# Attention scores as fp32r products on 64-row halves of the array, with the PSUM banks dealt anew

## The chip, the cores and the metric

One core of one Trainium2 chip runs the whole program. The metric is the device time in microseconds, the median of the runs shown; lower is better.

## The reference, cut to what matters

```python
xn = layernorm(x)                              # x is [2, 2048, 256]
q, k, v = xn @ Wq.T + bq, xn @ Wk.T + bk, xn @ Wv.T + bv      # 16 heads of 16
q, k = apply_rope(q), apply_rope(k)
att = softmax(where(tril, q @ k.T / 4, -inf))
s = (att @ v) @ Wo.T + bo
g = silu(moe_ffn(xn))                          # top 2 of 8 experts, capacity 1024, fallback FFN
out = x + s * g
```

Everything is float32 and is to stay near float32 in accuracy. So a product of q and k is made from parts: q is split into a high part and what remains, and products of parts are summed.

## The kernel before, in words

The program has four stages, one behind the other. `normalise_route_project` (line 86) normalises, routes, and projects q, k and v; `run_experts` (773) is the mixture of experts; `attend` (1060) is the attention, with the mix of the experts' outputs on POOL beside it; `finish` (1525) projects and gates the output.

**Projections.** A turn has four pieces (q and k, two halves of the heads each) of 128 rows by 512 tokens. Per piece ACT adds the bias (534), DVE turns it by the rope into `q` (660 to 667), ACT rounds it to a first bf16 part (`first`, 541), DVE takes the rest (673), ACT rounds that to the second part (`second`, 546), POOL subtracts for the third (513), between its indirect DMAs that send rows to the experts. SP stores the three parts (473) as `qk0`, `qk1`, `qk2`. The normalised rows for the experts lie in `store`, and later the first heads' q and k lie in the same place.

**Heads for attention.** `load_heads` (1018) fills, for one batch and a group of `HG` = 4 heads, tensors `qs` and `ks` of 98 rows: six pairs of parts (`PAIRS`) of 16 rows each, 96 rows (`KS`), so that one matmul of 96 rows sums six products; and two more rows, the parts of minus the row's maximum in `qs` against ones in `ks` (98 rows, `KM`). That is 24 DMAs for q and 6 for k, each into 16 partitions.

**Attention.** For each of 4 head groups and 2 batches (8 groups of work) there are S = 40 steps. A step of the score side, `STEPS`, is a chunk j of 512 queries (columns) by a tile k of 128 keys. Of the 40, 16 lie on the diagonal: they have 512, 384, 256 or 128 columns and a mask, a matmul of `ident_b` (128 by 128, bf16) with `hide_k` added into the same bank (1461). A step of the maxima side, `MAXES`, is a tile of 128 queries by a chunk of 512 keys; again 16 of 40 are diagonal, 128 to 512 columns wide, with a mask `hide_q` (1439). The maxima run LAG = 20 steps ahead of the scores, into the next group where they pass the end, and before the first group there is a head of 20 maxima steps alone.

PE issues per step, in this order (1490 to 1517): maxima of head 0; scores 0 and 1; maxima 1; scores 2 and 3; maxima 2; the values of the step two before; maxima 3. The maxima of a head wait for a free bank of three (`bank_free`, 1423). DVE reduces each bank to one column (1367); after a chunk's last step it negates, PE transposes (1446), DVE splits the result into two bf16 parts (1382, 1383), and SP carries these by two DMAs into the last rows of `qs` (1209), for which PE waits at the first step of the chunk (1498). Scores of two heads fill one of two pairs of banks; ACT takes the exponential of a pair at once, 1024 wide (1332), and PE waits for that before it writes the pair again (1457). The values (1473) are float32 matmuls, 32 columns of the array per head, four heads into one bank `p_y`; ACT copies it out at the end of a chunk (1321). PSUM: 4 banks for scores, 3 for maxima, 1 for values.

SP's order in a group (1237): load of the next group's heads and values, maxima rows of chunk 2, y of chunks 0 and 1, maxima rows of chunk 3, then rows and y in turns. POOL, ACT and DVE keep fixed orders too.

## Time and profile before

| | |
|---|---|
| runs shown | 1591.10, 1600.92, 1600.93 us; median 1600.92 |
| profiled execution, first to last instruction | 1603.7 us (no other time is recorded for it) |
| PE busy | 1412.7 us, 88% |
| DVE busy | 1085.9 us, 68% |
| ACT busy | 809.0 us, 50% |
| POOL busy | 527.5 us, 33% |
| mean granted TensorE clock | 0.928 |
| projections, experts, attention | about 89 to 264, 277 to 569, 572 to 1534 us |

Times are of one execution taken by the profiler. PE is matmuls and PEld weight loads, which overlap; the ends of matmuls are modelled, so starts are the firmer numbers. The clock is the share of 2.4 GHz that was granted.

### The profile page before, as it was taken

The numbers are of one execution on the slowest core, as the hardware profiler recorded it, in microseconds if no ns is written. First come the engines' busy times: TensorE is split into PE (matmuls) and PEld (weight loads), VectorE is DVE, ScalarE is ACT, GpSimd is POOL, SyncE is SP. The second block draws the span as 40 slices with busy tenths as digits, with TensorE's granted clock in tenths as the row PEclk, the third lists the DMA queues.
The fourth block names the chain that finished last, engine by engine and source line by source line (L and its number), as shares of the span: only waits on it lengthen the run. The fifth ranks groups of instructions, "written<-read, shape, count | busy, mean of one in ns | idle before, by whom it ended". The sixth has DMA issues, their size and how long they took to land. (4 is left out here: it accounts for less than half of the span.)

```text
span 1603.7 us, 27331 instructions
## 1 busy us (share of the span) xinstructions
PE 1412.7 (88%) x8850; PEld 766.9 (48%) x8850; DVE 1085.9 (68%) x1961; ACT 809.0 (50%) x1070; POOL 527.5 (33%) x483
## 2 busy tenths in 40 slices
PE   2778884999999949999899999899998998999965
PEld 1457663888888912334333334333333333333244
DVE  7498784444444379878687788688787777878234
ACT  1235553444444301666565566565565665666831
POOL 3746666122111069899899200000000000000013
PEclk9679897999999966999899999999999999999987
DMA  8868886244326257316417206107008008000125
GB/s 284 297 245 270 274 275 231 93 124 135 108 92 91 41 185 109 97 48 105 100 52 112 62 9 87 40 8 103 26 8 120 8 8 124 20 8 25 34 94 203
DMA packets 139405, 174.52 MB, mean 109 GB/s; under 512 B 16593, under 2 KB 105042, under 8 KB 139026
## 3 DMA queue, kind: packets, MB, share of 16 engines
q1 hardware_dynamic: 131602, 151.97, 37.1%
q0 software_dynamic: 7680, 20.98, 4.7%
q8 instruction: 68, 1.11, 0.3%
q14 instruction: 55, 0.45, 0.1%
HBM read 96.88 MB, written 71.57 MB: 105 GB/s over the span
## 5 line engine op out<-in xcount | busy, mean ns | idle before, releaser
L1367 DVE TENSOR_REDUCE tops<-p_m 128x1 f32<-128x512 f32 (+3 forms) x1280 | 704.5, 602 | 175.3 <-PE p_m L1439 84.4
L1332 ACT ACTIVATE probs<-p_s 128x1024 f32<-128x1024 f32 (+3 forms) x640 | 545.3, 896 | 390.0 <-PE p_s L1458 200.6
L1473 PE MATMUL p_y<-probs,vs 128*32 128x512 f32 (+3 forms) x2560 | 300.7, 545 | 0.0
L1436 PE MATMUL p_m<-store 96*128 96x512 bf16 (+3 forms) x640 | 221.8, 379 | 47.0 <-DVE tops L1367 16.9
L1630 POOL TENSOR_TENSOR mix<-mix,x_kept 128x1024 f32<-128x1024 f32 x8 | 18.8, 2346 | 688.0 <-DVE mix L1623 688.0
L1436 PE MATMUL p_m<-ks,qs 96*128 96x512 bf16 (+3 forms) x640 | 209.8, 357 | 18.2 <-DMA qs<-top_part 15.2
L1458 PE MATMUL p_s<-store 98*128 98x512 bf16 (+3 forms) x640 | 182.8, 356 | 0.0
L1458 PE MATMUL p_s<-qs,ks 98*128 98x512 bf16 (+3 forms) x640 | 180.8, 355 | 1.5 <-ACT probs L1332 0.9
L1436 PEld LDWEIGHTS p_m<-store 96*128 96x128 bf16 x640 | 58.1, 99 | 214.8 <-DVE tops L1367 152.7
L1436 PEld LDWEIGHTS p_m<-ks,qs 96*128 96x128 bf16 x640 | 56.6, 98 | 179.4 <-DVE tops L1367 127.7
L952 DVE TENSOR_TENSOR hid_e<-p_eu,gelu_e 128x512 f32<-128x512 f32 x64 | 44.2, 691 | 118.4 <-ACT gelu_e L910 118.4
L1439 PE MATMUL p_m<-hide_q,ident_b 128*128 128x128 bf16 x512 | 115.5, 228 | 0.0
L1461 PE MATMUL p_s<-hide_k,ident_b 128*128 128x128 bf16 x512 | 103.0, 221 | 0.0
L1473 PEld LDWEIGHTS p_y<-probs,vs 128*32 128x32 f32 x2560 | 51.6, 108 | 96.5 <-issue 74.8
L1458 PEld LDWEIGHTS p_s<-qs,ks 98*128 98x128 bf16 x640 | 59.4, 99 | 59.1 <-ACT probs L1332 21.9
L910 ACT ACTIVATE gelu_e<-p_eg 128x512 f32<-128x512 f32 x64 | 38.3, 598 | 96.7 <-PE p_eu L82 96.7
L1458 PEld LDWEIGHTS p_s<-store 98*128 98x128 bf16 x640 | 61.0, 100 | 40.7 <-issue 5.1
L507 POOL DMA_INDIRECT xb<-store,send x64 | 70.8, 1106 | 25.9 <-issue 14.8
L82 PE MATMUL p_d<-w_h,hid_eh 128*128 128x256 f32 x256 | 72.8, 284 | 0.0
L82 PE MATMUL p_d<-w_h,hid_el 128*128 128x256 f32 x256 | 71.7, 280 | 0.0
L82 PE MATMUL p_d<-w_l,hid_eh 128*128 128x256 f32 x256 | 71.7, 280 | 0.0
L1284 POOL DMA_INDIRECT got<-ob,fetch x64 | 64.6, 1009 | 20.4 <-issue 9.7
(215 smaller groups left out, 2263.7 us busy)
## 6 DMA issues: line engine op xcount, KB each, us to landing
qk<-q_part SPq DMA_DIRECT2D x96, 128.0 KB, 2.2
xb<-zeros SPq DMA_DIRECT2D x8, 1024.0 KB, 6.1
v<-v_out SPq DMA_DIRECT2D x8, 1024.0 KB, 4.9
rows<-xb SPq DMA_DIRECT2D x8, 1024.0 KB, 7.4
ob<-e_out SPq DMA_DIRECT2D x8, 1024.0 KB, 5.5
vs<-v SPq DMA_DIRECT2D x8, 1024.0 KB, 17.7
yt<-y SPq DMA_DIRECT2D x32, 256.0 KB, 2.1
store<-qk SPq DMA_DIRECT2D x96, 64.0 KB
```

The source lines that it names most:

```text
L82: mm = pe.matmul(out, weights[a], moving[b], start=first and n == 0, stop=last and n == 2)
L507: nc.gpsimd.indirect_dma_start(a["xb"], bass.IndirectOffsetOnAxis(ap=send[:, k, t:t + 1], axis=0), xr_all[:, t, :], None).then_inc(sent, 16)
L910: s_.activation(gelu[n % 2][:], p_g[n % 2][:], ACT.Gelu).then_inc(gelu_ready, 1)
L952: v.tensor_tensor(hid[n % 2][:], p_u[n % 2][:], gelu[n % 2][:], ALU.mult).then_inc(hid_ready, 1)
L1284: nc.gpsimd.indirect_dma_start(got[k][t % 2][:], None, a["ob"], bass.IndirectOffsetOnAxis(ap=keep["fetch"][:, k, t:t + 1], axis=0)).then_i ...
L1332: s_.activation(probs[s % 3][:, 2 * r:2 * r + 2, 0:w], p_s[r][:, :, 0:w], ACT.Exp).then_inc(p_ready, 1)
L1367: v.tensor_reduce(tops[j % 2][:, h, t % TC, c:c + 1], p_m[unit[0] % MB][:, 0:w], AX.X, ALU.max).then_inc(max_read, 1)
L1436: mm = t_.matmul(out[:, 0:w], qs[bb][0:KS, j, h, (t % TC) * P:(t % TC + 1) * P], ks[bb][0:KS, h, c * CH:c * CH + w], start=True, stop=not ...
L1439: mm = t_.matmul(out[:, w - P:w], ident_b[:], hide_q[:], start=False, stop=True)
L1458: mm = t_.matmul(p_s[r][:, hh, 0:CH - skip], ks[b][:, h, k * P:(k + 1) * P], qs[b][:, j, h, skip:CH], start=True, stop=not diagonal)
L1461: mm = t_.matmul(p_s[r][:, hh, 0:P], ident_b[:], hide_k[:], start=False, stop=True)
L1473: mm = t_.matmul(p_y[h * R:(h + 1) * R, skip:CH], vs[b][:, k, h * R:(h + 1) * R], probs[s % 3][:, h, 0:CH - skip], start=(k == 0), stop=(s ...
```

## The change

q and k are split into two fp32r parts instead of three bf16 ones, and a product is high by high, high by low and low by high: 3 x 16 = 48 rows, 50 with the maxima. Head 2p lies in rows 0 to 49, head 2p + 1 in rows 64 to 113. POOL's third part and ACT's second go, DVE writes the low part, two stores replace three. The masks stay bf16 matmuls of 128 rows. Maxima of two heads go into a pair of banks (two pairs) and DVE reduces both with one instruction. Each head's scores have a single bank of three, and ACT takes the exponential of one head at a time, 512 wide. PE's order in a step is now: maxima pair 0; scores 0, 1, 2; maxima pair 1; score 3; values of two steps before. The load has 12 DMAs, the maxima rows 8 instead of 2. The first heads no longer lie in `store`, and two memsets of ones for them are on DVE at the start of the experts.

```diff
 F4 = F // 4
 KF = F // P
 SLOTS = E * CAP
-PAIRS = ((0, 0), (0, 1), (0, 2), (1, 0), (1, 1), (2, 0))
-KS = len(PAIRS) * HD
+HP = HG // 2
+HALF = P // 2
+Q_PARTS = ("h", "h", "l")
+K_PARTS = ("h", "l", "h")
+KS = len(Q_PARTS) * HD
 KM = KS + 2
 R = 2 * HD
 WW = 2 * KD * F + KF * D
...
-                            sp.wait_ge(q_part_ready[m], piece)
-                            sp.dma_start(a[f"qk{m}"][w, k].rearrange("p (n two) -> p n two", two=2)[:, pairs],
-                                         q_part[m][n % 2][:].rearrange("p (n two) -> p n two", two=2)).then_inc(q_stored[m][n % 2], 16)
+                        sp.wait_ge(high_ready, piece)
+                        sp.dma_start(a["qkh"][w, k][:, tok], q_high[n % 2][:].bitcast(F32)).then_inc(high_stored[n % 2], 16)
+                        sp.wait_ge(low_ready, piece)
+                        sp.dma_start(a["qkl"][w, k][:, tok], q_low[n % 2][:].bitcast(F32)).then_inc(low_stored[n % 2], 16)
...
                     def rest(n):
-                        dve.wait_ge(q_part_ready[0], i * 8 + (4 * u + n + 1 + CREDIT))
-
-                        dve.wait_ge(q_part_ready[2], i * 8 + (4 * u + max(n - 1, 0) + CREDIT))
-                        v.tensor_tensor(q_rest[n % 2][:], q[n % 2][:], q_part[0][n % 2][:],
-                                        ALU.subtract).then_inc(q_rest_ready, 1)
+                        dve.wait_ge(high_ready, i * 8 + (4 * u + n + 1 + CREDIT))
+
+                        dve.wait_ge(low_stored[n % 2], i * (16 * 4) + (16 * (2 * u + n // 2) + CREDIT))
+                        v.tensor_tensor(q_low[n % 2][:], q[n % 2][:], q_high[n % 2][:].bitcast(F32),
+                                        ALU.subtract).then_inc(low_ready, 1)
...
+            for e in range(2):
+                v.memset(keep["heads"][1][e * HALF + R:(e + 1) * HALF].bitcast(F32), 1.0).then_inc(ones_rows, 1)
             for c in range(RC):
...
 
-    for w, dst in enumerate(into):
-        for n, pair in enumerate(PAIRS):
-            src = a[f"qk{pair[w]}"][w].rearrange("k p n -> (k p) n")
+    for w, (dst, parts) in enumerate(zip(into, (Q_PARTS, K_PARTS))):
+        for n, part in enumerate(parts):
+            src = a[f"qk{part}"][w].rearrange("k p n -> (k p) n")
             src = src[bass.ds(i * (HG * HD) + hg * (HG * HD), HG * HD), b * T:(b + 1) * T]
-            src = src.rearrange("(h d) n -> d h n", d=HD)
-            if w == 1:
-                sp.dma_start(dst[n * HD:(n + 1) * HD], src).then_inc(sem, 16)
-            else:
-
-                for c in range(CPB):
-                    sp.dma_start(dst[n * HD:(n + 1) * HD, c], src[:, :, c * CH:(c + 1) * CH]).then_inc(sem, 16)
+            src = src.rearrange("(p e d) n -> e d p n", e=2, d=HD)
+            for e in range(2):
+                first = e * HALF + n * HD
+                sp.dma_start(dst[first:first + HD].bitcast(F32), src[e]).then_inc(sem, 16)
...
         part = [sb(f"part{n}", [P, D]) for n in range(3)]
 
-        p_s = [ps(f"p_s{r}", [P, 2, CH]) for r in range(2)]
-        MB = 3
-        p_m = [ps(f"p_m{r}", [P, CH]) for r in range(MB)]
+        SB, MB = 3, 2
+        p_s = [ps(f"p_s{r}", [P, CH]) for r in range(SB)]
+        p_m = [ps(f"p_m{r}", [P, 2, CH]) for r in range(MB)]
         p_y = ps("p_y", [P, CH])
...
 
-        LOADS = (CPB + 1) * len(PAIRS)
+        LOADS = 2 * (len(Q_PARTS) + len(K_PARTS))
+
+        def half(h):
+
+            return h // 2, h % 2 * HALF
 
...
                 for m in range(2):
-                    sp.dma_start(qs[b][KS + m:KS + m + 1, j].rearrange("o h (t n) -> o (h t) n", t=TC),
-                                 top_part[m][j % 2][:]).then_inc(top_stored[j], 16)
+                    for h in range(HG):
+                        p, top = half(h)
+                        row, first = top + KS + m, (h % 2 * HP + p) * TC
+                        sp.dma_start(qs[b][row:row + 1, p, j * CH:(j + 1) * CH].bitcast(F32).rearrange("o (t n) -> o t n", t=TC),
+                                     top_part[m][j % 2][first:first + TC].bitcast(F32)).then_inc(top_stored[j], 16)
 
             def y_out(i, b, j):
                 sp.wait_ge(y_ready, count(i, b, CPB, j + 1, CREDIT))
...
-                    for r in range(2):
-                        act.wait_ge(s_made, count(i, b, 2 * S, 2 * s + r + 1))
-                        s_.activation(probs[s % 3][:, 2 * r:2 * r + 2, 0:w], p_s[r][:, :, 0:w], ACT.Exp).then_inc(p_ready, 1)
+                    for h in range(HG):
+                        n = HG * s + h
+                        act.wait_ge(s_made, count(i, b, HG * S, n + 1))
+                        s_.activation(probs[s % 3][:, h, 0:w], p_s[n % SB][:, 0:w], ACT.Exp).then_inc(p_ready, 1)
...
+                for p in range(HP):
                     dve.wait_ge(max_made, value(i, b, unit[0] + 1))
-                    v.tensor_reduce(tops[j % 2][:, h, t % TC, c:c + 1], p_m[unit[0] % MB][:, 0:w], AX.X, ALU.max
+                    v.tensor_reduce(tops[j % 2][:, p::HP, t % TC, c], p_m[unit[0] % MB][:, :, 0:w], AX.X, ALU.max
                                     ).then_inc(max_read, 1)
                     unit[0] += 1
...
+            def maxima(i, b, n, bb, p):
 
                 j, t, c = MAXES[n]
                 w = min(CH, (t + 1) * P - c * CH)
                 diagonal = c == j
                 bank_free(i, b)
                 out = p_m[unit[0] % MB]
-                mm = t_.matmul(out[:, 0:w], qs[bb][0:KS, j, h, (t % TC) * P:(t % TC + 1) * P], ks[bb][0:KS, h, c * CH:c * CH + w],
-                               start=True, stop=not diagonal)
+                for e in range(2):
+                    rows = slice(e * HALF, e * HALF + KS)
+                    mm = t_.matmul(out[:, e, 0:w], qs[bb][rows, p, t * P:(t + 1) * P], ks[bb][rows, p, c * CH:c * CH + w],
+                                   start=True, stop=not diagonal)
                 if diagonal:
-                    mm = t_.matmul(out[:, w - P:w], ident_b[:], hide_q[:], start=False, stop=True)
+                    for e in range(2):
+                        mm = t_.matmul(out[:, e, w - P:w], ident_b[:], hide_q[:], start=False, stop=True)
                 mm.then_inc(max_made, 1)
                 unit[0] += 1
 
             def turn(i, b, j, nth):
...
                 j, k = STEPS[s]
-                r, hh = divmod(h, 2)
                 skip = P * max(k - TC * j, 0)
                 diagonal = k >= TC * j
-                if hh == 0:
-
-                    pe.wait_ge(p_ready, count(i, b, 2 * S, 2 * (s - 1) + r + 1 if b or s else 0, CREDIT))
-                mm = t_.matmul(p_s[r][:, hh, 0:CH - skip], ks[b][:, h, k * P:(k + 1) * P],
-                               qs[b][:, j, h, skip:CH], start=True, stop=not diagonal)
+                n = HG * s + h
+                p, top = half(h)
+                rows = slice(top, top + KM)
+
+                pe.wait_ge(p_ready, count(i, b, HG * S, max(n - SB + 1, 0), CREDIT))
+                mm = t_.matmul(p_s[n % SB][:, 0:CH - skip], ks[b][rows, p, k * P:(k + 1) * P],
+                               qs[b][rows, p, j * CH + skip:(j + 1) * CH], start=True, stop=not diagonal)
                 if diagonal:
-                    mm = t_.matmul(p_s[r][:, hh, 0:P], ident_b[:], hide_k[:], start=False, stop=True)
-                if hh == 1:
-                    mm.then_inc(s_made, 1)
+                    mm = t_.matmul(p_s[n % SB][:, 0:P], ident_b[:], hide_k[:], start=False, stop=True)
+                mm.then_inc(s_made, 1)
 
             def values(i, b, s):
                 j, k = STEPS[s]
                 skip = P * max(k - TC * j, 0)
-                pe.wait_ge(p_ready, count(i, b, 2 * S, 2 * s + 2, CREDIT))
+                pe.wait_ge(p_ready, count(i, b, HG * S, HG * (s + 1), CREDIT))
                 if k == 0:
 
...
                     scores(i, b, s, 1)
+                    scores(i, b, s, 2)
                     if leads:
                         maxima(i, b, n, bb, 1)
-                    scores(i, b, s, 2)
                     scores(i, b, s, 3)
-                    if leads:
-                        maxima(i, b, n, bb, 2)
                     if s == 2:
                         pe.wait_ge(v_loaded[b], i * 16 + 16)
                     if s >= 2:
                         values(i, b, s - 2)
-                    if leads:
-                        maxima(i, b, n, bb, 3)
                     if n is not None and turns_at(n, own):
                         j = MAXES[(n - 1) % S][0]
                         turn(i, b, j, count(i, b, CPB, {2: 1, 3: 2, 0: 3, 1: 4}[j], HEAD_TURNS))
```

## Rows read from the trace of the kernel before

**Rows 1.** Timeline, ACT's copies of y: start us, duration us, engine, line, work [idle before, releaser].

```profile
1089.52 0.59 ACT L1321 COPY y<-p_y 128x512 f32<-128x512 f32 x1 [1.81 <-PE p_y L1473]
...
1206.41 0.58 ACT L1321 COPY y<-p_y 128x512 f32<-128x512 f32 x1 [1.81 <-PE p_y L1473]
```

**Rows 2.** Windows: length; busy us of PE, PEld, DVE, ACT, POOL; clock; DMA share; GB/s.

```profile
614.00:627.00 13.00, 11.42 (x32) 2.68 (x31) 12.32 (x25) 0.00 (x0) 11.94 (x15) 0.50 0.87 137
1126.00:1128.00 2.00, 1.40 (x4) 0.66 (x5) 0.69 (x1) 0.00 (x0) 0.00 (x0) 0.50 0.01 3
1134.00:1167.00 33.00, 32.80 (x241) 12.90 (x239) 26.77 (x56) 21.28 (x26) 0.00 (x0) 1.00 0.03 10
```

**Rows 3.** Timeline of PE over one full step; x2 is two in one piece.

```profile
1016.52 0.60 PE L1436 MATMUL p_m<-ks,qs 96*128 96x512 bf16 x2
1016.97 0.60 PE L1458 MATMUL p_s<-qs,ks 98*128 98x512 bf16 x2
1017.40 0.38 PE L1436 MATMUL p_m<-ks,qs 96*128 96x512 bf16 x1
...
1018.05 0.38 PE L1436 MATMUL p_m<-ks,qs 96*128 96x512 bf16 x1
1018.36 1.07 PE L1473 MATMUL p_y<-probs,vs 128*32 128x512 f32 x8
1019.36 0.39 PE L1436 MATMUL p_m<-ks,qs 96*128 96x512 bf16 x1
```

**Rows 4.** Timeline of DVE and ACT in the same step.

```profile
1016.27 3.16 DVE L1367 TENSOR_REDUCE tops<-p_m 128x1 f32<-128x512 f32 x5 [0.15 <-PE p_m L1436]
...
1017.60 1.94 ACT L1332 ACTIVATE probs<-p_s 128x1024 f32<-128x1024 f32 x2
```

**Rows 5.** Timeline of PE at the start of a step with diagonal scores.

```profile
1115.24 0.60 PE L1436 MATMUL p_m<-store 96*128 96x512 bf16 x2
1115.69 0.33 PE L1458 MATMUL p_s<-store 98*128 98x384 bf16 x1
1115.85 0.22 PE L1461 MATMUL p_s<-hide_k,ident_b 128*128 128x128 bf16 x1
1115.91 0.33 PE L1458 MATMUL p_s<-store 98*128 98x384 bf16 x1
```

**Rows 6.** Timeline of PE in the projections, around the bias of one row.

```profile
185.65 0.28 PE L82 MATMUL p_vd<-wqkv_l,xh_in 128*128 128x256 f32 x1
185.77 0.28 PE L82 MATMUL p_vd<-wqkv_h,xl_in 128*128 128x256 f32 x1
185.98 0.38 PE L750 MATMUL p_vd<-bv_h,ones_rowr 1*128 1x256 f32 x1
186.20 0.28 PE L751 MATMUL p_vd<-bv_l,ones_rowr 1*128 1x256 f32 x1
186.41 0.39 PE L82 MATMUL p_vd<-wqkv_h,xh_in 128*128 128x256 f32 x1
```

**Rows 7.** Groups by form: count, busy us, mean ns, idle before and its releasers.

```profile
L1367 DVE TENSOR_REDUCE tops<-p_m 128x1 f32<-128x512 f32 x896 | 565.8, 682 | 94.9 <-PE p_m L1436 81.4 <-PE p_m L1439 8.8
L1332 ACT ACTIVATE probs<-p_s 128x1024 f32<-128x1024 f32 x448 | 435.7, 1024 | 290.2 <-PE p_s L1458 200.6 <-PE p_s L1461 88.9 <-issue 0.2
...
L1332 ACT ACTIVATE probs<-p_s 128x512 f32<-128x512 f32 x64 | 36.8, 597 | 30.9 <-PE p_s L1461 30.8
...
L1367 DVE TENSOR_REDUCE tops<-p_m 128x1 f32<-128x128 f32 x128 | 33.6, 284 | 25.7 <-PE p_m L1439 22.3
```

**Rows 8.** Timeline of SP's queue and of PE's stall at step 12.

```profile
1091.30 12.13 SPq L1030 DMA_DIRECT2D qs<-qk  x24
...
1108.65 13.32 SPq L1209 DMA_DIRECT2D store<-top_part  x2
...
1126.60 0.61 PE L1436 MATMUL p_m<-store 96*128 96x512 bf16 x1 [3.27 <-DMA store<-top_part]
```

**Rows 9.** Group of POOL in the projections.

```profile
L513 POOL TENSOR_TENSOR q_part<-q_rest,q_part 128x512 bf16<-128x512 f32 x32 | 40.7, 1273 | 44.6 <-ACT q_part L546 44.2
```

More of the change, by code:

```diff
@@ L572, in _ @@
                     s_.copy(hid_h[:], hid[:]).then_inc(hid_high, 1)
-                    second(1)
                     bias(3)
@@ L1480, in _ @@
             for n in range(LAG):
-                for h in range(HG):
-                    maxima(None, 0, n, 0, h)
+                for p in range(HP):
+                    maxima(None, 0, n, 0, p)
                 if n - 1 in ENDS:
```

91 lines of the change are left out of this document (39 added, 52 removed).

## The prediction

> **What bounds the kernel now.** I read the times of one head group first. A group is 40 steps; its last copy of y comes at 1089.52 us and the next group's at 1206.41 us, so a group lasts 116.9 us [rows 1]. Eight of them are more than half of the 1603.7 us span. Then the windows: from 1134 to 1167 us TensorE (PE) is busy 32.80 of 33 us at the granted clock 1.00 (2.4 GHz), VectorE (DVE) 26.77 and ScalarE (ACT) 21.28 [rows 2]. So PE sets the pace, DVE comes close behind, ACT is free a third of the time.
>
> The PE timeline of one full step shows what PE does [rows 3]. One matmul of 512 columns costs (1017.40 - 1016.97) / 2 = 0.215 us. The step is four maxima, four scores and the values: 8 x 0.215 = 1.72; then from 1018.05 + 0.215 to 1018.36 there are 0.095 us in which nothing streams, although the values wait for nothing; the values take until 1019.36, 1.00 us, of which 4 passes x 512 columns at 2.4 GHz are 0.853, so 0.147 go between the last value and the next maxima. Sum 2.84, the step's length. In it the eight value instructions of four heads, each on 32 columns of the array, run beside each other; the maxima and scores (96 and 98 rows) follow one another. The two idle bits, 0.24 us together, sit exactly where the array changes its shape. In a diagonal step the mask matmul costs little: score at 1115.69, mask at 1115.85, next score at 1115.91, that is 0.06 us for the mask, because 98*128 and 128*128 keep the shape [rows 5].
>
> What a change of shape costs is seen again in the projections [rows 6]. Matmuls of 256 fp32r columns start 0.12 us apart. The one-row matmul of the bias starts at 185.98, where 185.89 would have been due, the second at 186.20, the next full-height one at 186.41. Two matmuls of 0.107 us of columns each take 0.43 us between two changes: at each change about 0.10 us of drain and then about 0.11 us in which the fp32r weights load in the open, since they couldn't load ahead. With bf16 weights the open part is less: 0.147 - 0.10 = 0.05 us [rows 3].
>
> **The change part by part.** All sums are against the profiled 1603.7 us; the median of the runs shown is 1600.92, 2.8 less, which I take off at the end.
>
> (a) Halves side by side. Maxima and scores shrink from 96 and 98 rows to 48 and 50, in the upper or lower 64 rows of the array, so two heads can stream at once. The trace of before has no two row halves at once; bounds: none gained (the next matmul waits), or all. I take all, as the nearest row, the column quarters of the values [rows 3], does that. Per head and group the causal widths add up to 24 x 512 + 4 x (128+256+384+512) = 17,408 columns = 34 full widths. Maxima: two of four heads disappear, 2 x 34 x 0.215 = -14.6 us. Scores: only heads 0 and 1 are neighbours without a mask between them, in the 24 full steps: 24 x 0.215 = -5.2. fp32r matmuls start about 0.01 us later each (0.12 for 256 columns against 0.107 of array time [rows 6]): 80 pairs and 136 score slots, +2.2.
>
> (b) Changes of shape. The masks stay bf16 matmuls of 128 rows. After the change every mask on a diagonal leaves the half-height shape and every following score or maxima comes back. Leaving costs 0.10 + 0.05 = 0.15, coming back to fp32r 0.10 + 0.11 = 0.21. A step with diagonal scores has 4 leavings and 3 returns before the values (the fourth mask is followed by the values, a change that is there today): 4 x 0.15 + 3 x 0.21 = 1.23 us, and 16 of 40 steps are such: +19.7. A diagonal maxima step has two pairs, each with one leaving and one return: 2 x 0.36 = 0.72 us, 16 times: +11.5. The return after the values costs 0.21 in place of 0.147, 40 times: +2.5. Bounds for this whole part: 0, if 64 rows against 128 is no change of shape, and the +33.7 that I take; rows 6 show 1 row against 128, the closest there is.
> The Trainium skill has the same in "TensorEngine Tiling (Array Packing)", Key Properties: "Mode switching requires drain", and it lists 64x128 as a configuration beside 128x128. Rows 6 agree for one row; for 64 rows it is the page alone, and by it the sum stays at +33.7.
>
> (c) Three single banks for the exponentials. The fourth score reuses the bank of the first. From the first score's start: 0.385 us until it is in PSUM, 0.03 until ACT begins (the scores of 1016.97 end at 1017.57, ACT starts at 1017.60 [rows 3, 4]), 0.597 for one bank [rows 7], some 0.05 to release it: 1.06 us. Meanwhile PE has three slots, 3 x 0.23 = 0.69. It waits 0.37 and then loads weights in the open, 0.11: +0.48 in 24 full steps, +11.5; in the 8 of them with diagonal maxima (b) already fills some 0.34, so +8.8. Behind this waiting score stand the values and the next step's maxima, so all of it is paid. ACT itself: a 1024-wide exponential takes 1024 ns, two 512-wide 2 x 597, +170 ns each [rows 7]; a full step then needs about 2.0 to 2.4 us of ACT, less than the new step. Not a bound.
>
> (d) DVE. One reduce of 1024 in place of two of 512: back to back five take 3.16 us, 0.62 each [rows 4], and by width 682 - 284 = 398 ns for 384 columns, 1.04 ns a column [rows 7]; two of 512 take 1.24, one of 1024 about 1.16. Saved 0.08 x 80 per group on an engine that waits for PE anyway: 0. In the head of the stage (20 steps without scores), where DVE is busy 12.32 of 13 us [rows 2], 40 x 0.08 = -3 us once.
>
> (e) The load of the next heads. SP issues it in 30 DMAs from 1091.30 on, then the values, then the two rows of maxima at 1108.65, which get out only 13.32 us later; PE stands 3.27 us for them at 1126.60 [rows 8], and then runs at clock 0.50 (1.2 GHz) for a few us [rows 2]. The new load has 12 DMAs with the same bytes into groups of 16 partitions as before, so I leave its duration; the maxima rows become 8 DMAs in place of 2, six more at some 0.5 us on SP (the load's 24 take 12.13 [rows 8]), +3. But PE's first 12 steps of a group, 37 us with the stall, become 8 diagonal and 4 full ones and last over 40, so the rows are there in time: the stall goes, -3.3, and most of the slow stretch behind it, -2.7. Bounds -6 and +3.
>
> (f) Projections: POOL's third part (32 x 1.27 us [rows 9]) and ACT's second copy go, the chain of a piece loses two hand-overs; what is stored grows by a third in bytes. DVE and PE work there remains. Bounds 0 and -40 us; I take -12. The two memsets on DVE at the start of the experts stand beside the first loads: 0.
>
> Per group: -14.6 - 5.2 + 2.2 + 33.7 + 8.8 - 6.0 = +18.9. The last group has maxima in half its steps only, so 7.5 groups: +142. With -3 and -12: +127, 1731; less 2.8: 1728. One more term: PE now streams half as many rows and stops more often, and it has run at clock 0.50 both in the head, where it waits for DVE, and after a stop [rows 2]. I allow one slow stretch of 3 us of array time per two groups, +12: **1740 us**.
> Another page of the Trainium skill, "TensorE: Matmul & The Clock Gate" (Why this matters for your kernels), ties the loss of the clock to gaps between bursts; by it nothing would be lost here, 1728.
>
> **Rivals.**
> 1. Shape changes between 64 and 128 rows are free. Then (b) is 0: per group -14.6 - 5.2 + 2.2 + 8.8 = -8.8, the stall stays since PE arrives as early as now; 7.5 x -8.8 - 15 = -81: 1520. For it: no row shows 64 rows. Against it: both kinds that rows show do cost. Chance 0.15; it decides from about half the price of (b) downwards.
> 2. Changes at about half price: there are 112 + 64 + 40 = 216 of them in a group, and 0.075 less for each is -16.2: 18.9 - 16.2 = +2.7 per group, +5 in all: 1606. Chance 0.05.
> 3. The halves do not overlap: 19.8 back per group, 7.5 x 19.8 = 149: 1889. Chance 0.12. The values' quarters speak against it.
> 4. The clock is lost for long. The array work of a new group is about 29 (values) + 15 (maxima) + 24 (scores) + 5 (masks) = 73 us at full clock. At 0.50 half of the time, 36 more per group: 1728 + 8 x 36 = 2016; in a fifth of the time 1845. For it: the head ran at 0.50 with PE busy 11.42 of 13 us. Against: steady steps today hold 1.00. Chance 0.18.
> The forecast itself, 0.50, with its own range 1650 to 1840.
>
> **Numbers.** Likeliest 1740. 1570 to 1960 leaves out most of the free case and the worst of the clock case, 2 in 10. A measurement here tells about 1% from no change: faster 0.15, same 0.05, slower 0.80.
>
> **What would show it.** PE timeline of a diagonal step: score, then its mask 0.15 us after the score's columns end, next score 0.21 after the mask's; step 3.5 to 4.4 us. Full steps near 2.8, with PE waiting before the fourth score for ACT. Two maxima of a pair starting within 0.11 us. No wait for the maxima rows at step 12. Clock near 1.00 in the middle of groups. Wrong if masks still cost 0.06, if pairs start 0.23 apart, or if the clock row reads 0.5 to 0.8.

## The result, and the profile after

The changed kernel takes 2184.78 us (median of 5 runs, 2133.05 to 2196.66), the kernel before on the same chip 1596.78 (5 runs): ratio 1.343, 95% interval 1.332 to 1.354. Medians here count every execution, while ratios and intervals count only those close to a kernel's fastest, here 2133.05 and 2161.33 us, since the others ran a few per cent slower at a lower clock. Forecast was 1740, range 1570 to 1960. The profiled execution spans 2131.3 us and its forecast was 1740 + 2.8, so the question is where some 390 us more than forecast went.

The page of the profile after, its busy times:

```profile
PE 1983.7 (93%) x8850; PEld 1014.8 (48%) x8850; DVE 1053.8 (49%) x1323; ACT 880.1 (41%) x1678; POOL 475.6 (22%) x451
PEclk9899799999655675655557567565557756555758
```

PE is busy 571 us longer than before, with half as many rows to a product. The second line says where to look: from the eleventh of the 40 slices (533 us) to the end of the attention, the granted clock reads 5 to 7 tenths. The timeline of ACT's copies of y answers to [rows 1]:

```profile
1149.77 0.59 ACT L1316 COPY y<-p_y 128x512 f32<-128x512 f32 x1 [1.19 <-PE p_y L1473]
...
1327.07 0.59 ACT L1316 COPY y<-p_y 128x512 f32<-128x512 f32 x1 [1.18 <-PE p_y L1473]
```

This group is 177.3 us where it was 116.9. Windows of the changed kernel, columns as in [rows 2]:

```profile
1149.77:1327.07 177.30, 176.75 (x772) 72.23 (x772) 87.87 (x92) 80.64 (x164) 0.00 (x0) 0.62 0.20 31
1200.00:1234.00 34.00, 34.00 (x138) 13.59 (x137) 16.79 (x15) 15.02 (x32) 0.00 (x0) 0.50 0.02 8
1236.00:1253.00 17.00, 16.95 (x101) 7.24 (x102) 8.43 (x13) 9.40 (x19) 0.00 (x0) 1.00 0.01 2
640.00:1400.00 760.00, 753.55 (x3212) 307.53 (x3212) 366.42 (x381) 335.18 (x683) 216.64 (x250) 0.61 0.23 42
```

Look at the second row: in 34 us PE shows not a moment without work, and the clock is 0.50 (1.2 GHz). So it does not look like a clock that falls because PE stands still; a busy PE can hide short pauses, as ends are modelled, and the 48-row kernel below settles it. In the third row the same kind of work runs at 1.00. The last row's clock, 0.61 between 640 and 1400 us, was 0.97 before; I use this stretch for all kernels below.

The stretches at full clock let each step of the prediction be read. PE's timeline, a full step and then a diagonal one (answers to [rows 3, 5]):

```profile
1130.85 1.06 PE L1473 MATMUL p_y<-probs,vs 128*32 128x512 f32 x8
1131.85 0.50 PE L1435 MATMUL p_m<-ks,qs 48*128 48x512 f32 x2
1132.18 0.63 PE L1459 MATMUL p_s<-qs,ks 50*128 50x512 f32 x3
1132.42 0.62 PE L1435 MATMUL p_m<-ks,qs 48*128 48x512 f32 x2
1133.27 0.49 PE L1459 MATMUL p_s<-qs,ks 50*128 50x512 f32 x1 [0.23 <-ACT probs L1328]
1133.69 1.07 PE L1473 MATMUL p_y<-probs,vs 128*32 128x512 f32 x8
...
1241.59 0.50 PE L1459 MATMUL p_s<-qs,ks 50*128 50x512 f32 x1
1242.02 0.23 PE L1462 MATMUL p_s<-hide_k,ident_b 128*128 128x128 bf16 x1
1242.18 0.49 PE L1459 MATMUL p_s<-qs,ks 50*128 50x512 f32 x1
1242.60 0.23 PE L1462 MATMUL p_s<-hide_k,ident_b 128*128 128x128 bf16 x1
```

From values to values the full step takes 1133.69 - 1130.85 = 2.84 us, exactly as before: maxima and scores lie side by side (three scores end 0.63 after the first begins), and the time won is waited away before the fourth score, for ACT. In the diagonal step a score with its mask takes 1242.18 - 1241.59 = 0.59 us; a score of 0.23 leaves 0.36 for the mask, where the kernel before had 0.06 us [rows 5]. At half clock a full step reads:

```profile
1223.68 1.93 PE L1473 MATMUL p_y<-probs,vs 128*32 128x512 f32 x8
1225.54 0.79 PE L1435 MATMUL p_m<-ks,qs 48*128 48x512 f32 x2
1226.13 1.05 PE L1459 MATMUL p_s<-qs,ks 50*128 50x512 f32 x3
1226.56 1.05 PE L1435 MATMUL p_m<-ks,qs 48*128 48x512 f32 x2
1227.45 0.79 PE L1459 MATMUL p_s<-qs,ks 50*128 50x512 f32 x1
1228.17 1.94 PE L1473 MATMUL p_y<-probs,vs 128*32 128x512 f32 x8
```

4.49 us, with no wait for ACT left.

### The profile page after: what moved, and what is told of

Same layout as the page of the kernel before. It is cut to its first block and busy times, and to the rows that moved or that the text cites. A ratio compares the mean times of both kernels' runs of the same rounds, so it can differ in the third digit from the quotient of the medians.

```text
span 2131.3 us, 27076 instructions
## 1 busy us (share of the span) xinstructions
PE 1983.7 (93%) x8850; PEld 1014.8 (48%) x8850; DVE 1053.8 (49%) x1323; ACT 880.1 (41%) x1678; POOL 475.6 (22%) x451
## 5 line engine op out<-in xcount | busy, mean ns | idle before, releaser
L1363 DVE TENSOR_REDUCE tops<-p_m 128x2 f32<-128x1024 f32 (+3 forms) x640 | 677.6, 1065 | 682.2 <-PE p_m L1435 342.2
L1328 ACT ACTIVATE probs<-p_s 128x512 f32<-128x512 f32 (+3 forms) x1280 | 625.8, 534 | 849.8 <-PE p_s L1462 447.7
L1459 PE MATMUL p_s<-qs,ks 50*128 50x512 f32 (+3 forms) x1280 | 602.6, 598 | 8.1 <-ACT probs L1328 7.5
L1435 PE MATMUL p_m<-ks,qs 48*128 48x512 f32 (+3 forms) x1280 | 472.5, 629 | 27.4 <-DVE tops L1363 13.4
L1473 PE MATMUL p_y<-probs,vs 128*32 128x512 f32 (+3 forms) x2560 | 471.4, 830 | 0.0
L1435 PEld LDWEIGHTS p_m<-ks,qs 48*128 48x128 f32 x1280 | 231.2, 274 | 397.8 <-issue 247.9
L1459 PEld LDWEIGHTS p_s<-qs,ks 50*128 50x128 f32 x1280 | 291.9, 279 | 184.8 <-ACT probs L1328 94.9
L1462 PEld LDWEIGHTS p_s<-hide_k,ident_b 128*128 128x128 bf16 x512 | 51.8, 101 | 138.0 <-issue 121.0
L1297 POOL TENSOR_SCALAR part<-got,cw 128x256 f32<-128x256 f32 x64 | 58.5, 924 | 8.0 <-DMA got<-ob,fetch 8.0
L945 DVE TENSOR_TENSOR hid_el<-hid_e,hid_eh 128x512 fp32r<-128x512 f32 x64 | 58.6, 916 | 0.7
```

Of the source, the lines that this page charges most:

```text
L945: v.tensor_tensor(hid_l[c][:, f], hid[(n - 1) % 2][:], hid_h[c][:, f].bitcast(F32), ALU.subtract).then_inc(hid_low, 1)
L1297: st.mark(g.tensor_scalar(part[k][:], got[k][t % 2][:], cw[:, 2 + k, t:t + 1], None, ALU.mult))
L1328: s_.activation(probs[s % 3][:, h, 0:w], p_s[n % SB][:, 0:w], ACT.Exp).then_inc(p_ready, 1)
L1363: v.tensor_reduce(tops[j % 2][:, p::HP, t % TC, c], p_m[unit[0] % MB][:, :, 0:w], AX.X, ALU.max).then_inc(max_read, 1)
L1435: mm = t_.matmul(out[:, e, 0:w], qs[bb][rows, p, t * P:(t + 1) * P], ks[bb][rows, p, c * CH:c * CH + w], start=True, stop=not diagonal)
L1459: mm = t_.matmul(p_s[n % SB][:, 0:CH - skip], ks[b][rows, p, k * P:(k + 1) * P], qs[b][rows, p, j * CH + skip:(j + 1) * CH], start=True, s ...
```

## Experiments

The times are medians of four to ten executions, or of one where it says single. The clock is that of one profiled execution between 640 and 1400 us. That execution need not be the median one: it took 2133.1 us for the changed kernel, 1804.4 for masks grouped, 1754.2 for lower head first and 1741.3 for values in mid-step. So small differences in this column say little by themselves.

| kernel | us | before, same chip | clock |
|---|---|---|---|
| changed | 2184.8 | 1596.8 | 0.61 |
| 64-row masks | 1757.9 | 1601.9 | 0.75 |
| masks grouped | 1865.9 | 1601.9 | 0.78 |
| changed, no masks (single) | 1736.5 | 1601.9 | 0.73 |
| before, no masks (single) | 1571.3 | 1601.9 | 0.96 |
| before, 48 rows (single) | 2482.3 | 1596.9 | 0.50 |
| before, 48 rows, no masks (single) | 2153.1 | 1596.9 | 0.50 |
| before, new banks | 1615.1 | 1596.9 | 0.97 |
| changed, old banks | 2223.7 | 1596.9 | 0.56 |
| before, 68 rows (single) | 1590.8 | 1598.0 | 0.97 |
| before, 82 rows (single) | 1585.0 | 1598.0 | 0.96 |
| 64-row masks, lower head first | 1733.5 | 1598.0 | 0.79 |
| paired masks too | 1727.1 | 1598.0 | 0.80 |
| before, 64-row masks (single) | 1935.9 | 1600.2 | 0.83 |
| before, 48-row maxima (single) | 2000.5 | 1600.2 | 0.73 |
| the same, new banks (single) | 1827.4 | 1600.2 | 0.77 |
| paired, values in mid-step | 1710.7 | 1598.8 | 0.79 |
| old banks, all in pairs | **1580.3** | 1595.4 | 0.91 |
| the same, last maxima behind the values | 1624.4 | 1600.2 | 0.86 |

### Masks in half shape, masks grouped, no masks

Masks of 64 rows, for maxima (scores alike; `ident_b`, `hide_q`, `hide_k` hold both halves of the matrix in each half of the partitions):

```diff
-                    for e in range(2):
-                        mm = t_.matmul(out[:, e, w - P:w], ident_b[:], hide_q[:], start=False, stop=True)
+                    for g in range(2):
+                        for e in range(2):
+                            at = slice(e * HALF, (e + 1) * HALF)
+                            mm = t_.matmul(out[:, e, w - P + g * HALF:w], ident_b[at, g], hide_q[at, g, g * HALF:],
+                                           start=False, stop=g == 1)
```

> The changed kernel with each 128-row mask cut into two 64-row bf16 matmuls that lie in the half of the array where the head's product lies, so the array's shape changes only around the values and the transposes. Three theories of why the clock stood near 0.6 in the attention of the changed kernel. T1, pauses and height together: the pauses of a changing shape leave the array empty on top of products that use half of its rows; take the pauses of the 40 or so masks per step pattern away and the clock comes back in most of a group: granted clock 0.85 to 1.00 over the attention, a group 103 to 120 us from y copy to y copy against 177.3, total 1500 to 1640. T2, height alone: products of 48 to 50 rows are too little work for the clock whatever stands between them: clock stays 0.55 to 0.70, a group 140 to 165 us, total 1880 to 2070. T3, the bank waits (third single bank, pairs of maxima) leave PE without work often enough: they are unchanged, so clock 0.55 to 0.70 and a group above 150 us. T2 and T3 are told apart by the kernels that keep the old banks.

Grouped:

```diff
                 if diagonal:
-                    mm = t_.matmul(p_s[n % SB][:, 0:P], ident_b[:], hide_k[:], start=False, stop=True)
-                mm.then_inc(s_made, 1)
+                    late.append(([p_s[n % SB][:, 0:P]], hide_k, s_made))
+                else:
+                    mm.then_inc(s_made, 1)
...
                     scores(i, b, s, 2)
+                    masks()
```

> The changed kernel with the masks of a diagonal step issued in three bunches (after the third score, after the second maxima pair in the same bunch order, after the fourth score) instead of one behind each product: the same matmuls, fewer changes of shape. T1 (pauses and height together): a middle course, group 120 to 165 us, clock 0.65 to 0.90, total 1650 to 2050, in any case clearly under 2184.8. T2 (height alone): only the pauses' own time goes, about 60 changes of 0.1 to 0.2 us at half clock, so 8 to 15 us per group off 177.3 and the clock as it was, total 2070 to 2120. T3 (bank waits): no gain or a loss, as single banks are handed to ACT later; 2150 to 2250.

Without masks (`if diagonal:` made `if False:`), changed kernel and kernel before:

> The changed kernel with the causal mask left out: the diagonal blocks are taken without their mask matmuls, so the output is not the reference's. It takes away 112 masks a group and their shape changes. T1: clock 0.9 to 1.0 in mid-attention, group 98 to 112 us. T2 (height alone): clock still 0.55 to 0.70, group 140 to 160. T3 (bank waits): clock 0.55 to 0.70. Against the kernel with 64-row masks it tells what the mask matmuls themselves cost: about 112 x 0.05 = 6 us a group at full clock.

> The kernel before with the causal mask left out: the mask matmuls on the diagonal blocks are gone, the output is not the reference's. Control for the one above. All theories: clock stays 1.00 in mid-group, the 112 masks of about 0.05 us go where PE sets the pace, so a group 110 to 115 us against 116.9 and a total of 1550 to 1595. If it falls by more, the masks cost more than their columns in the kernel before too.

Taking changes of shape away gives back 427 us (1757.9; four executions of 1723.1 to 1789.0) and, by grouping alone, 319 us (1865.9; 1804.4 to 1896.7): far more than the 8 to 15 us a group at which the pauses saved by grouping were put, so the clock comes back with them. For the grouped masks T1's ranges held. For the 64-row masks and for no masks they did not: without any mask the changed kernel still runs at 0.73, beside 0.96 of the kernel before without masks. None of T1 to T3 is right alone: masks are a large part, and something else keeps the clock low. (The expectations count 112 masks a group. The trace has 512 for maxima and 512 for scores in eight groups, so 128.)

### Half shape alone, banks alone

```diff
-PAIRS = ((0, 0), (0, 1), (0, 2), (1, 0), (1, 1), (2, 0))
+PAIRS = ((0, 0), (0, 1), (1, 0))
```

> The kernel before with only three of its six products of parts, so 48 rows for maxima and 50 for scores, all in the upper half of the array; three products are left out, so the scores are less exact; masks, banks and order as before. It tests height and shape changes alone, without halves side by side and without fp32r or new banks. If height and changes of shape cost the clock (theory H and P of the first runs, where clock came back only to 0.72 to 0.80 without masks): clock 0.55 to 0.80 in the attention and a total of 1750 to 2250, although less is computed. If the new banks or fp32r are what costs it (theory K): clock stays 1.00 in mid-group, only the price of the 216 changes a group, total 1620 to 1780.

> The same with the masks left out as well, so the shape changes only around the values. H (height alone is enough): clock 0.6 to 0.8 as in the changed kernel without masks, total 1680 to 1850. K (banks or fp32r): clock 1.00 in mid-group, 1560 to 1640. The difference between this run and the one above is what the masks' changes of shape do.

The kernel before with the new `p_s`, `p_m`, waits and order of the diff, and the changed kernel with the old ones:

> The kernel before, bf16 and 96 or 98 rows, with the new deal of the banks and the new order alone (two pairs for maxima, one instruction a pair, three single banks for scores). The full computation. H and P: clock 1.00 in mid-group, and the fourth score's wait for ACT is added: +4 to +9 us a group on 116.9, minus what DVE and POOL give: total 1600 to 1680. K: clock 0.6 to 0.8, total over 1750.

> The changed kernel, fp32r on halves, with the banks and the order of the kernel before (three single banks for maxima, two pairs for scores): the other part of the change alone. The full computation. H and P: clock 0.55 to 0.75 still, total 2000 to 2250; the maxima no longer lie side by side, so a step is longer at full clock, yet more of the array stands full. K: clock 0.9 to 1.0, total 1650 to 1750.

Windows of the 48-row kernel without masks:

```profile
640.00:1400.00 760.00, 753.27 (x2598) 196.03 (x2597) 389.42 (x695) 296.94 (x339) 229.52 (x265) 0.50 0.15 34
```

Its timeline, from the values of one full step to those of the next:

```profile
1157.96 1.93 PE L1476 MATMUL p_y<-probs,vs 128*32 128x512 f32 x8
...
1163.34 1.93 PE L1476 MATMUL p_y<-probs,vs 128*32 128x512 f32 x8
```

With half of the products left out, and no masks, it is 582 us slower than its partner with 96 rows. PE is busy 753 of 760 us at 0.50. Pauses too short for the profile don't explain it either. The step takes 5.38 us; by the prediction's count, eight products of 512 columns and 2048 columns of values, its columns at 1.2 GHz are 5.12 us of that, an estimate of 95%. The kernel before has 2.56 of 2.84 us [rows 3], 90%, and holds 1.00. H named the right side, but both of its ranges were too low: it asked for at most 2250 and 1850 us, and the two kernels took 2482 and 2153. K has fallen: the banks alone, at 96 rows, cost 1.0096 (interval 1.0061 to 1.0132) at clock 0.97, and with the old banks the changed kernel is at 1.388 (1.378 to 1.397), clock 0.56.

### Rows, or the shape of the array?

Four of the six products and two rows of zeros, 66 and 68 rows:

```diff
-KS = len(PAIRS) * HD
+KS = len(PAIRS) * HD + 2
```

> The kernel before with four of its six products of parts and two rows of zeros, so maxima of 66 rows and scores of 68: few rows, yet the instruction takes the whole array as 96 rows do, and no shape changes are added. Two products are left out, the scores are less exact. It parts the two causes that were still together in the 48-row kernels (0.50 all through the attention, 2482 us). H1, the rows that a matmul fills set the clock: at 66 to 68 rows the clock is well below 1.00, at 0.5 for much of the attention, total 1750 to 2150. H2, the half-array shape or its changes set it: clock 1.00 in mid-group as at 96 rows, total 1590 to 1610.

> The kernel before with five of its six products, maxima of 80 rows and scores of 82, otherwise as before; one product is left out. H1: between 68 and 98 rows, so either clock 1.00 still (then the limit lies below 80 rows here) or some stretches at 0.50, total 1597 to 1800. H2: clock 1.00 in mid-group, total 1590 to 1610.

Windows of the 68-row kernel:

```profile
640.00:1400.00 760.00, 746.67 (x5206) 291.20 (x5208) 613.32 (x1163) 472.03 (x569) 234.12 (x270) 0.97 0.26 52
```

H1 has fallen as far as 66 rows. 66 and 68 rows leave the clock where 96 and 98 do; 48 and 50 rows bring it to 0.50. What changes in between is that the product takes half of the array: two 48-row products in opposite halves run in 0.50 us together, where one alone takes 0.49. These runs can't tell that from the count of rows itself, as nothing between 50 and 66 was run.

### Changes of shape, or the share in half shape?

Kernel before, each mask as two matmuls in the upper half; kernel before with `KX = 48` rows for maxima alone, in the old and in the new order:

```diff
-                    mm = t_.matmul(out[:, w - P:w], ident_b[:], hide_q[:], start=False, stop=True)
+                    for g in range(2):
+                        mm = t_.matmul(out[:, w - P:w], ident_b[0:P // 2, g], hide_q[0:P // 2, g], start=False, stop=g == 1)
...
-                mm = t_.matmul(out[:, 0:w], qs[bb][0:KS, j, h, (t % TC) * P:(t % TC + 1) * P], ks[bb][0:KS, h, c * CH:c * CH + w],
+                mm = t_.matmul(out[:, 0:w], qs[bb][0:KX, j, h, (t % TC) * P:(t % TC + 1) * P], ks[bb][0:KX, h, c * CH:c * CH + w],
```

> The kernel before with each 128-row mask cut into two 64-row bf16 matmuls, both in the upper half; the full computation. Much changing of shape (in diagonal steps around every mask), but little work in half shape: 224 matmuls of 128 columns a group. C, the changes themselves hold the clock down: clock 0.5 to 0.7 in diagonal stretches, total over 2000. W, the share of the work that runs in half shape does: clock near 1.00 in mid-group; a group grows by the price of the changes alone, 112 masks by 0.2 to 0.4 us where PE sets the pace, 22 to 45 us a group, total 1760 to 1940.

> The kernel before with its maxima from three of the six products, 48 rows in the upper half (a maximum that is a little off only shifts the exponent, so the result is the full one); scores of 98 rows, masks, banks and order as before. About a third of the columns of a step in half shape, and in a full step 8 changes of shape, as maxima and scores alternate. C and W both let the clock fall here: 0.5 to 0.8, total 1900 to 2500. It is the partner of the next run.

> The same 48-row maxima on the kernel with the new deal of the banks (two maxima one behind the other, then three scores, two maxima, one score, the values): the same work in half shape, with 4 to 5 changes of shape in a full step instead of 8. C: clock clearly above that of the run before, by 0.1 or more. W: the same clock within 0.05 and only the pauses of 4 changes a step less, about 40 x 4 x 0.2 = 32 us a group at full clock.

Windows of the kernel with half masks, then of the one with 48-row maxima:

```profile
1100.00:1120.00 20.00, 20.00 (x89) 5.56 (x85) 8.04 (x13) 5.02 (x7) 0.00 (x0) 0.50 0.50 71
...
1160.00:1180.00 20.00, 20.00 (x121) 6.26 (x123) 16.74 (x28) 13.89 (x16) 0.00 (x0) 1.00 0.04 14
```

```profile
1040.00:1060.00 20.00, 20.00 (x60) 3.04 (x63) 8.76 (x13) 7.87 (x8) 0.00 (x0) 0.50 0.00 0
...
1240.00:1260.00 20.00, 20.00 (x104) 4.85 (x103) 15.14 (x27) 11.63 (x12) 0.00 (x0) 1.00 0.00 1
```

Half masks: 0.50 around the ends of the later chunks, 1.00 in between; W's total held, its "near 1.00" did not, and C's "over 2000" did not either (1935.9). Half maxima: few and many changes give 0.77 and 0.73 between 640 and 1400 us, W by the bound set. But from the end of the first group to the end of the last the same two profiles have 0.85 and 0.74, C by the bound set, so this pair decides nothing. The second fence warns against a plain share: the same kernel runs whole stretches of 20 us without a gap at 0.50 and others at 1.00. Its seven groups after the first last 157.1, 199.6, 128.0, 199.6, 128.0, 197.5 and 122.3 us. In single runs both changes of shape and half-shape work go with a lower clock; how they add up stays open.

### Can halves pay?

Lower head first in the second pair (`for e in (1, 0)`), then masks of an upper and a lower head in turns:

> The changed kernel with 64-row masks, and in the second maxima pair of a step the lower head first. In that order the third score (upper half) has the lower maxima beside it, and the upper maxima have the fourth score (lower half) beside them; in the order of the change those two scores ran alone. The full computation. H1 (filled rows): two of eight half-height products no longer run alone, the array is fuller and a full step 0.2 us shorter at full clock; clock 0.85 to 1.00, total 1480 to 1680 against 1757.9. H2 (shape changes): clock as it was, about 0.78, total 1700 to 1760 for the shorter step alone.

> The same order, and in diagonal steps the products of an upper and a lower head first and then their 64-row masks in turns, upper and lower, so that masks lie side by side too. The full computation. H1: clock at least that of the kernel above and diagonal steps shorter, 112 x 0.05 / 2 = 3 us a group or more at full clock; total 20 to 80 us below the kernel above. H2: 10 to 30 us below it. A rival to both: exponentials of the first scores start later, as their masks come after two products, and ACT is what PE waits for; then no gain or up to 20 us of loss.

Ratios 1.069 (1.061 to 1.077) and 1.082 (1.075 to 1.089), medians 1733.5 and 1727.1 us. No gain over the 64-row masks is shown: their executions lie between 1723.1 and 1789.0, these between 1708.1 and 1773.2 and between 1721.9 and 1740.4, and the clocks 0.79 and 0.80 against 0.75 are one execution each. The first total lies inside H2's range; H1's clock of 0.85 was not reached. In the stretches at full clock a full step still takes about 2.8 us, for the wait for ACT. So I moved the values before the fourth score:

```diff
                     scores(i, b, s, 2)
                     masks()
+                    if s >= 2:
+                        values(i, b, s - 2)
...
                     scores(i, b, s, 3)
                     masks()
-                    if s >= 2:
-                        values(i, b, s - 2)
```

> The paired kernel (64-row masks, products of an upper and a lower head side by side) with the values moved from the end of a step to between the third and the fourth score. The full computation. In the paired kernel's stretches at full clock a full step takes 2.82 us, as in the kernel before: the fourth score waits some 0.2 us for ACT, since there are three single banks, and ACT then sits idle 0.8 to 1.0 us while PE is at the values. Theory B, bank wait: with 1.0 us of values in that place the wait is covered and ACT has work meanwhile; a full step at full clock is 2.2 to 2.4 us. Theory on the clock, that pauses and lone half-height products are what the clock suffers from: fewer pauses, so clock 0.80 or more; then a group 95 to 115 us, total 1480 to 1620. Rival R: a denser step in half shape changes nothing for the clock, which stays at 0.75 to 0.80; PE is bound by the clock, not by ACT, in the stretches at 0.50, and only those at full clock get shorter: total 1640 to 1710 against 1727. Second rival: the values split the half-shape work into two parts, so there are two more changes of shape a step and the clock falls further: over 1750.

PE's timeline, that kernel:

```profile
1194.02 1.06 PE L1500 MATMUL p_y<-probs,vs 128*32 128x512 f32 x8
...
1196.44 0.50 PE L1485 MATMUL p_s<-qs,ks 50*128 50x512 f32 x1 [0.21 <-ACT probs L1331]
1196.87 1.07 PE L1500 MATMUL p_y<-probs,vs 128*32 128x512 f32 x8
```

2.85 us again. My theory of the cover fell: the wait only moved to the third score. With three banks, one of the step's scores always waits for the exponential of a score three places back. Ratio 1.066 (1.060 to 1.072), which is 1.5% below the paired kernel's 1.082; what gave that is not shown, and the clock of 0.79 stayed where rival R put it. The remedy to try is four banks, the old deal, with every product in a pair of halves:

```diff
                     if leads:
                         maxima(i, b, n, bb, 0)
                     scores(i, b, s, 0)
                     scores(i, b, s, 1)
                     if leads:
-                        maxima(i, b, n, bb, 1)
-                    scores(i, b, s, 2)
-                    scores(i, b, s, 3)
-                    if leads:
-                        maxima(i, b, n, bb, 2)
+                        maxima(i, b, n, bb, 2)
                     if s >= 2:
                         values(i, b, s - 2)
-                    if leads:
-                        maxima(i, b, n, bb, 3)
```

Here `maxima(..., 0)` issues heads 0 and 1, `maxima(..., 2)` heads 2 and 3, and `scores(..., r)` both heads of pair r; the maxima have three single banks and the scores two pairs, as in the kernel before.

> fp32r halves and 64-row masks, on the old deal of the banks (three single banks for maxima, two pairs for scores, exponentials 1024 wide), in a new order: maxima of heads 0 and 1, scores 0 and 1, scores 2 and 3, maxima 2 and 3, values; every two products are an upper and a lower head side by side, and so are their masks. The full computation. In the kernel with the values moved a full step at full clock still took 2.85 us, since with three single banks the wait for ACT only went to the third score. Here four banks take scores, so that a pair waits for an exponential of the step before. Theory B: at full clock a full step takes 2.2 to 2.4 us (four DVE reductions of about 0.57, or 2 exponentials of 0.9, or 4 x 0.25 + 1.0 of PE, whichever is longest); if the denser array then holds the clock (0.9 or more), total 1450 to 1560, which would beat the kernel before. Rival R: the clock stays at 0.75 to 0.80 since half shape is what it suffers from; total 1600 to 1690. Second rival: three single banks for maxima make DVE the bound with waits in each step; 2.8 us a full step again, total 1700 or more.

```profile
640.00:1400.00 760.00, 721.49 (x5955) 334.32 (x5957) 602.93 (x1142) 459.56 (x556) 220.61 (x254) 0.91 0.31 57
```

1580.3 us, ratio 0.989 (0.985 to 0.993): 28% below the changed kernel and 1.1% below the kernel before, clear of the interval but small. Clock 0.91. Where do the last 1.1% come from? The first maxima of the attention start here and in the kernel before at

```profile
554.99 0.47 PE L1440 MATMUL p_m<-ks,qs 48*128 48x128 f32 x2 [15.04 <-DMA hide_k<-in_hide_before_row]
```

```profile
572.54 0.29 PE L1436 MATMUL p_m<-store 96*128 96x128 bf16 x1 [8.82 <-DMA hide_k<-in_hide_before_row]
```

The profiled executions span 1579.9 and 1603.7 us, 23.8 apart, and 17.5 of that is won before the attention begins, in the projections that make two parts instead of three. The attention itself gives the other 6, less than executions of this one kernel differ by (1573.0 to 1583.0). So the halves of the array by themselves win next to nothing here. The timeline at full clock, a step whose scores are diagonal:

```profile
1067.32 0.49 PE L1440 MATMUL p_m<-ks,qs 48*128 48x512 f32 x2
...
1068.59 0.18 PEld L1440 LDWEIGHTS p_m<-ks,qs 48*128 48x128 f32 x1 [0.32 <-DVE tops L1366]
1069.02 0.16 PEld L1488 LDWEIGHTS p_y<-probs,vs 128*32 128x32 f32 x8 [0.25 <-issue]
...
1070.02 0.19 PEld L1440 LDWEIGHTS p_m<-ks,qs 48*128 48x128 f32 x2 [0.84 <-DVE tops L1366]
1070.02 0.49 PE L1440 MATMUL p_m<-ks,qs 48*128 48x512 f32 x2
```

2.70 us, and most full steps take the same, 0.14 less than before; the fourth maxima wait for DVE's first reduction of the step, with the values behind them. The clock came back further than the rival asked, but theory B's step of 2.2 to 2.4 us did not come, and its total of at most 1560 did not either. Maxima of head 3 behind the values:

> The kernel of the run before (halves side by side, 64-row masks, old banks) with the maxima of head 3 moved behind the values. The full computation. In the run before (1580.3 us, clock 0.91 between 640 and 1400 us) a full-width step took 2.70 us at full clock: PE issued the values only after the fourth maxima, and those waited for DVE's first reduction of the step. With the values in between that wait is covered, and a step goes down to DVE's four reductions of 0.62 us, 2.48 us, where the maxima are 512 wide. Theory B: 0.15 to 0.2 us in the 24 wide maxima steps a group and less in the others, 4 to 6 us a group, total 1530 to 1560 if the clock holds. Rival R: the lone fourth maxima and one more break in the pairs lower the clock from 0.91, so no gain: 1575 to 1640. Third: the transpose at the end of a chunk comes later by a maxima matmul and its row is late at the group's start; at most 2 us a group.

R by its range: 1624.4 us, ratio to the kernel before 1.016 (1.013 to 1.019), clock 0.86. A full step at full clock:

```profile
657.50 1.07 PE L1488 MATMUL p_y<-probs,vs 128*32 128x512 f32 x8
...
660.20 1.07 PE L1488 MATMUL p_y<-probs,vs 128*32 128x512 f32 x8
```

It is 2.70 us again, so the move won nothing in the step, and the clock was lower: over the whole program 0.86 to 0.87 in all six executions, 0.89 to 0.90 in the four of the kernel before it. That two maxima are alone again is the likely reason for the clock; it was not tested apart.

## Why the prediction was wrong

Most terms held in side and rough size. One failed, the clock, and it is nearly the whole miss.

- Halves side by side, (a): right. A pair of maxima takes 0.50 us in the timeline, one score alone 0.49. Rival 3 is out.
- Changes of shape, (b): right in kind, a little too dear. The forecast put 0.15 + 0.21 = 0.36 us on top of score and mask, taken from one-row matmuls [rows 6]. In the rows above, the mask starts 0.22 us after the score's 0.213 us of columns and the next score 0.11 us after the mask's 0.053: 0.32 in all, and divided the other way round. Diagonal steps at full clock take 3.1 to 4.3 us where 3.5 to 4.4 were forecast. At half the price it would be 0.18, so rivals 1 and 2 are out.
- Banks, (c): right in the changed kernel: PE is wholly idle for 0.23 us, and from the last maxima's columns (started at 1132.66) to the fourth score it is 0.40, against 0.37 + 0.11; full step 2.84 against "near 2.8". With 96 rows it costs less, since PE is later there: 1% in all.
- DVE, (d): 0, as said. A 1024-wide reduction takes 1225 ns (1160 forecast), two of 512 took 1240 back to back [rows 4], and DVE is no bound.
- Load and maxima rows, (e): the stall is gone. PE's waits for these rows before, in all, times and longest:

```profile
PE p_m L1436 <- DMA qs<-top_part: 15.2, 3, 6.5
PE p_m L1436 <- DMA store<-top_part: 14.1, 3, 6.9
```

The changed kernel has no such wait of a microsecond. On SP's queue the eight DMAs of the rows take 10.54 us at step 12, where the two took 13.32 [rows 8]; 6.20 and 12.69 of that are the first one's, and each of the others takes about 0.6. PE comes later than before, and how much of that is the slow clock can't be parted here.
- Projections, (f), -12: right in side, too small. PE's first matmul of the experts in the changed kernel and in the one before:

```profile
255.90 1.51 PE L965 MATMUL p_t<-ident,rows 128*128 128x128 f32 x6 [15.77 <-DMA nw<-in_normw]
```

```profile
277.18 1.09 PE L976 MATMUL p_t<-ident,rows 128*128 128x128 f32 x4 [21.15 <-DMA nw<-in_normw]
```

That is 21.3 us earlier, within the bounds of 0 and -40. In every profiled kernel with the new projections it comes between 246 and 259 us, in every one with the old ones between 269 and 283. At the start of the attention 19.8 us are left (552.72 against 572.54).

- The clock, +12: the step that failed. I allowed "one slow stretch of 3 us of array time per two groups". From the first maxima to the last copy of y the attention takes 1508.1 us (552.72 to 2060.86) where it took 960.7 (572.54 to 1533.25), 547 more. The forecast for it was 142 - 3 + 12 = 151 more. The 396 us between are the whole miss and 8 us over, which the projections gave back. A group was forecast at 135.8; the seven distances between the last copies of y average 183.3. The steps show that this is the clock: with diagonal maxima and scores one takes 3.95 to 4.30 us at full clock, as (b) said, and 6.0 to 6.9 at half. It was rival 4's mechanism, given 0.18, and its price of 2016 was still low. It priced half of the array's work at 0.50. From the first group's end to the last's the clock averages 0.59, so 82% of the time ran at 0.50 (0.59 = 1 - 0.5 x 0.82). What I held against it, that steady steps ran at 1.00, was from rows that all take the whole height of the array; no row of before has half of it, except one-row matmuls. I read the head's 0.50 as a matter of idle time. The runs show that PE can run at 0.50 for as long as the attention lasts, without a gap, when its products have 48 and 50 rows.

The Trainium skill, "TensorE: Matmul & The Clock Gate" (Why this matters for your kernels), ties the loss to gaps between bursts. Here the measurement differs: 34 us without a gap at 0.50, and 753 of 760 us busy at 0.50 in the 48-row kernel without masks. By that rule I had written 1728.

What stays open: how changes of shape and half-shape work add up; why one kernel holds 1.00 for over 160 us and then 0.50 for as long with the same steps; how far fp32r against bf16 plays a part (48 rows without masks: 0.50 in bf16, one half at a time and the old banks; 0.73 in fp32r with both halves at once and the new banks: three things differ, of which the banks alone, at 96 rows, cost no clock).

## What to carry to other kernels

Before packing two small matmuls into the halves of the array, price the clock: measure a stretch in that shape and read its granted clock, even where PE is never idle. The one kernel with halves that came out ahead here kept everything in them, masks too, always with an upper and a lower one next to each other, and gave each stage enough banks: halving PE's work shows nothing where the next score waits for ACT. Even so its attention won only some 6 us of 961, so look first at what else the change saves, here the projections. Products of 66 and 68 rows, two of them zeros, kept the full clock and took no longer than 96 and 98 (one run); filling up a product of 64 rows or fewer to more than 64 is worth a try.

## What the hardware showed that I had not expected

- The clock went to 0.50 and stayed there with PE busy 757 of 760 us on products of 48 and 50 rows (2482 us); with twice the products in 96 rows it took 1597.
- 66 and 68 rows are as good as 96 and 98: 0.97 and 1590.8 us.
- The same kernel has two paces. Two of its groups take 128.0 us at clock 1.00, PE busy throughout; two take 199.6 us at a mean of 0.60, PE busy for 196.4.
- At half clock the waits vanish: a full step is 4.49 us with none, where 2.84 at full clock holds 0.23 of waiting.
